# A causal attention layer on 8 cores: x in four lots, an earlier table load, paired score banks, and a mask by GpSimd selects

## The chip, the cores and the metric

The kernel runs on all 8 NeuronCores of one Trainium2 chip. Each core has TensorE (PE, with its weight loads shown apart as PEld), VectorE (DVE), ScalarE (ACT), GpSimd (POOL) and SyncE (SP), which issue their own instructions in order and meet at semaphores. The metric is the device time of the slowest core in microseconds (us), as a median over runs.

## The reference

```python
x = L0_attn_x                                  # (2, 1024, 128) fp32
xn = _layernorm(x, axis=-1)
x = x + attn(xn, WQ, WK, WV, WO) + ffn(xn, kernel, input_scale, kernel_scale, bias)

def attn(x, WQ, WK, WV, WO):                   # 16 heads of 8 columns
    mask = where(triu(ones((S, S)), k=1), -inf, 0.0)
    Q, K, V = heads(x @ WQ), heads(x @ WK), heads(x @ WV)
    score = einsum('bhqd,bhkd->bhqk', Q, K) / sqrt(8) + mask
    score = exp(score - max(score, axis=-1, keepdims=True))
    score = score / sum(score, axis=-1, keepdims=True)
    return merge_heads(einsum('bhqk,bhkd->bhqd', score, V)) @ WO

def ffn(x, ...):                               # 128 -> 128, operands rounded to fp8
    x_q, k_q = fp8(bf16(x) / s_in), fp8(kernel / s_k)
    return bf16(x_q @ k_q * (s_in * s_k)) + bias
```

## The kernel before, in words

Four cores share one of the two sequences: core `share` takes every fourth query (`SQ` = 256 queries as `QT` = 2 tiles of 128, in 8 strips of 32) and all 1024 keys (`KT` = 8 tiles). The host passes the core's queries as `xq` and all positions as `xk` in two halves, so x stands in 10 tiles of 128 positions.

**Front.** x lands in three pieces. DVE takes the statistics of the tiles in two lots (`LOTS`), ACT the root, DVE the reciprocal and the normalisation `xn`; POOL normalises one tile. PE transposes the tiles in three chunks (`turn_x`), ACT copies them (`xnT`), PE projects queries and keys in fp32 (`project`), and ACT and DVE copy the result to `qk`. For the later matmuls `qk` is cut into three bf16 parts: ACT rounds (`cut_part`), POOL takes the residuals (`take_rest`, `take_low`), and 18 DMAs on the SP and ACT queues spread the parts over rows of `qt` and `kr`. Ahead of all that PE runs `WARM` matmuls of 512 columns on zeros.

**Groups.** The 16 heads are taken as 4 groups of 4. For each group there are two passes over the scores.
- A pass: the maxima. PE fills ten banks (`A_BANKS`, each of up to 4 key tiles x 128 keys for a strip of queries) in a ring of three PSUM banks (`max_scores`), and DVE reduces each (`take_max`). Group 0 runs in fp32 from `qk` and `q_first`, the others in bf16 from `kr` and `qt`. Where keys and queries meet on the diagonal, PE adds the mask by a further matmul. In a bank the first two heads use one half of the array's rows and the last two the other; the next bank has them swapped (`half_of`). Behind a group's tenth bank DVE joins the maxima and cuts them in three parts.
- Turn (`turn_max`): PE writes queries and negated maxima into one PSUM bank, ACT (groups 0 to 2) or DVE (group 3) copies it to `qz`.
- Scores: five steps for a group (`STEPS`), each of 256 columns for 4 heads in two banks (`scores`), with the mask added by two or four small matmuls on `bits`; ACT's exponential writes `probs` (`exponentiate`, a ring of `P_RING` = 6). The last step of a group has 128 columns for a head.
- Values: PE multiplies `probs` with V in fp32 (`values`); V has a column of ones, so that the sums come with it. Behind a group's fifth step ACT copies the result (`raw`), PE turns it back (`turn_out`), and DVE divides.

POOL quantises weights and x for the dense product (`quantise`), between which and the end it only adds the bias (`dense_bias`, behind the dense product). Behind the last group: turn, divide, transpose, multiply with WO, add, store.

**Order.** PE's work is written out by hand in `ORDER`, one letter for an operation, and ACT and DVE follow the same list: x turn of the last x tiles, p their projection, v projection of V for half of the keys, A one bank of maxima, T turn of the maxima, S a step of scores, V a step of values, O turn of an output, D dense product. The letters are numbered from 0 below, so A13 is the fourteenth A, and group g has A10g to A10g+9 and steps 5g to 5g+4.

## Time and profile before

| | |
|---|---|
| median of 3 runs | 63.09 us (62.91 to 63.37) |
| the profiled execution | 62.89 us |
| its span on the slowest core, core 1 | 61.4 us (all cores 60.5 to 61.4) |
| busy: PE, DVE, ACT, POOL | 52.5, 39.2, 32.1, 28.6 us |
| share of the last chain: PE, DVE, issue, DMA, ACT | 70%, 8%, 6%, 6%, 5% |

The span runs from the first to the last instruction of a core, and the time of the execution includes what lies around it. Start times in the rows below count from the span's start. The chain is followed back from the last instruction, at each step to what released it.

### The profile page before, as it was taken

How to read it: one execution, taken by the hardware profiler on the slowest of the kernel's cores; microseconds unless marked ns; L12 is line 12 of the kernel's file. 1: busy time of each engine (PE TensorE's matmuls, PEld its weight loads, DVE VectorE, ACT ScalarE, POOL GpSimd, SP SyncE). 2: the span in 40 equal slices, each digit the busy share in tenths (PEclk: the TensorE clock that was granted, in tenths of full speed). 3: DMA queues.
4: the chain of work that ended last, by engine and by line, in shares of the span. 5: the costliest groups of instructions: out<-in, count | busy, mean ns of one | idle time of the engine just before them, and what ended most of it. 6: DMA issues, size and time to landing. Idle time of an engine off the chain costs nothing.

```text
span 61.4 us, 2566 instructions; the slowest of 8 cores (60.5 to 61.4 us)
## 1 busy us (share of the span) xinstructions
PE 52.5 (86%) x952; PEld 28.0 (46%) x952; DVE 39.2 (64%) x119; ACT 32.1 (52%) x50; POOL 28.6 (47%) x43
## 2 busy tenths in 40 slices
PE   0999678599998999939999999999999999994620
PEld 0333145232132787516544655635576667561410
DVE  2508596899709748876898888995497553024230
ACT  0090127644361403975975159763699489962300
POOL 4998040465517487777786888875000003000000
PEclk9999999999999999999999999999999999999998
DMA  0399611043872984000000000000000000000002
GB/s 0 77 281 153 184 27 28 0 106 84 244 208 61 276 204 116 5 11 0 0 11 0 5 11 0 0 11 0 0 11 0 0 5 11 0 0 11 0 0 85
DMA packets 4460, 3.41 MB, mean 56 GB/s; under 512 B 992, under 2 KB 4192, under 8 KB 4448
## 3 DMA queue, kind: packets, MB, share of 16 engines
q1 hardware_dynamic: 3008, 1.97, 13.3%
q10 hardware_dynamic: 1440, 1.28, 7.4%
q8 instruction: 8, 0.13, 0.9%
q14 instruction: 4, 0.03, 0.3%
HBM read 1.15 MB, written 0.13 MB: 21 GB/s over the span
## 4 chain that ended last, share of the span: by engine, by line
PE 70%; DVE 8%; issue 6%; DMA 6%; ACT 5%; DVEq 0%; ACTq 0%
PE ps L742 21%; PE ps L824 17%; PE ps L805 11%; DMA xs<-xq 6%; PE ps L688 4%; PE ps L748 3%; PE ps L667 2%; DVE stats L523 2%; PE ps L783 2%; PE ps L681 2%; PE ps L759 2%; DVE xn L286 2%; PE ps L811 2%; PE ps L867 1%; PE ps L767 1%
## 5 line engine op out<-in xcount | busy, mean ns | idle before, releaser
L577 DVE TENSOR_REDUCE half_max<-ps 128x1 f32<-128x512 f32 (+1 forms) x32 | 20.0, 652 | 5.5 <-PE ps L748 4.6
L492 ACT ACTIVATE probs<-ps 128x1024 f32<-128x1024 f32 (+1 forms) x20 | 17.9, 938 | 4.0 <-PE ps L811 3.8
L824 PE MATMUL ps<-probs,vr 128*32 128x224 f32 (+7 forms) x256 | 11.2, 292 | 0.0
L742 PE MATMUL ps<-kr,qt 64*32 64x512 bf16 (+3 forms) x144 | 9.2, 331 | 1.0 <-ACT qz L502 0.9
L742 PE MATMUL ps<-qk,q_first 64*32 64x512 f32 (+3 forms) x96 | 7.8, 490 | 1.0 <-DVE qk L558 0.7
L805 PE MATMUL ps<-qz,kr 64*128 64x256 bf16 (+7 forms) x128 | 7.5, 225 | 0.1
L657 PE MATMUL ps<-idle 128*128 128x512 bf16 x14 | 5.5, 579 | 1.6 <-DVE idle L512 1.6
L824 PEld LDWEIGHTS ps<-probs,vr 128*32 128x32 f32 x256 | 5.0, 109 | 3.0 <-issue 2.0
L748 PE MATMUL ps<-bits 64*32 64x128 bf16 x128 | 5.6, 216 | 0.0
L385 POOL TENSOR_TENSOR rest<-qk,parts 128x512 f32<-128x512 f32 (+1 forms) x3 | 3.0, 999 | 5.4 <-ACT parts L447 5.4
L805 PEld LDWEIGHTS ps<-qz,kr 64*128 64x128 bf16 x128 | 3.2, 94 | 4.4 <-issue 4.0
L573 DVE TENSOR_REDUCE half_max<-ps 128x2 f32<-128x256 f32 (+1 forms) x8 | 4.4, 556 | 1.2 <-PE ps L748 0.6
L407 POOL TENSOR_TENSOR dense_bias<-dense,bias_sb 128x256 bf16<-128x256 bf16 x1 | 0.7, 667 | 9.2 <-DVE dense L626 9.2
L742 PEld LDWEIGHTS ps<-kr,qt 64*32 64x32 bf16 x144 | 3.0, 89 | 4.3 <-issue 3.0
L811 PE MATMUL ps<-bits 64*128 64x64 bf16 x64 | 4.3, 189 | 0.0
L742 PEld LDWEIGHTS ps<-qk,q_first 64*32 64x32 f32 x96 | 2.2, 105 | 4.5 <-issue 4.4
L657 PEld LDWEIGHTS ps<-idle 128*128 128x128 bf16 x14 | 1.9, 138 | 4.8 <-issue 4.6
L389 POOL TENSOR_TENSOR parts<-rest,parts 128x512 bf16<-128x512 f32 (+1 forms) x3 | 3.0, 992 | 2.2 <-ACT parts L447 2.2
L344 POOL MEMSET kr<- 128x4096 f32 x1 | 3.5, 3511 | 0.4 <-POOLq L871 0.4
L748 PEld LDWEIGHTS ps<-bits 64*32 64x32 bf16 x128 | 3.3, 93 | 0.8 <-issue 0.6
L429 ACT ACTIVATE xnT<-ps 128x512 f32<-128x512 f32 (+1 forms) x3 | 1.6, 526 | 3.8 <-PE ps L667 3.8
L502 ACT ACTIVATE qz<-ps 128x512 bf16<-128x512 f32 x3 | 1.8, 591 | 3.4 <-PE ps L767 3.4
(89 smaller groups left out, 74.1 us busy)
## 6 DMA issues: line engine op xcount, KB each, us to landing
kr<-parts SPq DMA_DIRECT2D x8, 128.0 KB, 2.7
kr<-parts ACTq DMA_DIRECT2D x4, 128.0 KB, 3.0
xs<-xk ACTq DMA_DIRECT2D x1, 256.0 KB, 3.8
w_sb<-w_in ACTq DMA_DIRECT2D x2, 128.0 KB, 5.1
xs<-xk SPq DMA_DIRECT2D x1, 256.0 KB, 5.8
qt<-parts SPq DMA_DIRECT2D x4, 64.0 KB, 2.4
xs<-xq SPq DMA_DIRECT2D x1, 128.0 KB, 3.7
qt<-parts ACTq DMA_DIRECT2D x2, 64.0 KB, 2.7
```

The source lines that it names most:

```text
L344: pool.memset(kr[:].rearrange("p n a t -> p (n a t)").bitcast(fp32), BF16_ONES).then_inc(rows_set, 1)
L385: pool.tensor_tensor(rest[:, CUTS[n]], qk[:, CUTS[n]], parts[:, 0, CUTS[n]], ALU.subtract).then_inc(rest_ready, 1)
L389: pool.tensor_tensor(parts[:, 2, CUTS[n]], rest[:, CUTS[n]], parts[:, 1, CUTS[n]], ALU.subtract).then_inc(part_ready[2], 1)
L492: act.activation(probs[:, n % P_RING, :].rearrange("p (b c) -> p b c", b=2)[:, :, 0:used], ps_scores[:, n % S_RING, :, 0:used], ACT.Exp, s ...
L573: return dve.tensor_reduce(flat[:, ends[0]:ends[1] + 1:ends[1] - ends[0]], bank[:, 0:2 * 128 * pieces[0][3]].rearrange("p (u k) -> p u k", ...
L577: last = dve.tensor_reduce(flat[:, at:at + 1], bank[:, col:col + 128 * tiles], AX.X, ALU.max, negate=True)
L657: pe.matmul(ps[:, 7, :], idle[:, 0:128], idle[:], start=True, stop=True)
L742: last = pe.matmul(bank[STRIP * n:STRIP * (n + 1), col:col + tiles * 128], queries, keys, start=(m == 0), stop=not masked and m == len(pie ...
L748: last = pe.matmul(bank[STRIP * n:STRIP * (n + 1), col:col + 128], strip_eye[rows, 0:STRIP], mask[rows, :], start=False, stop=col == maske ...
L805: pe.matmul(banks[:, h, at:at + width(t)], tile_keys(2 * g + a, t)[rows], qz[rows, 2 * g + a, STRIP * t:SQ], start=(at == 0), stop=False, ...
L811: last = pe.matmul(banks[:, h, col:col + 2 * width(t)].rearrange("p (a q) -> p a q", a=2)[:, :, 0:STRIP], mask[rows, :], strip_eye[rows, 0 ...
L824: last = pe.matmul(ps_out[32 * j:32 * j + 32, STRIP * t:SQ], vr[:, t, VC * (J * g + j):VC * (J * g + j) + VW], probs[:, n % P_RING, at:at ...
```

## The change

- **x in four lots.** The second piece of x is split into two of two tiles, so `LOTS` has 2, 2, 2 and 4 tiles; statistics, root, reciprocal, normalisation, transposes, projection and copy go lot by lot. All copies of `qk` are ACT's; DVE's copy of half of the keys is gone. POOL normalises another tile. The loads stand in another order on the SP and ACT queues. DVE computes the dense scales (`take_factors`) after A3 instead of before A0. `WARM` goes from 14 to 9.
- **Exp table ahead of V.** ACT's first exponential, which loads the table, stands ahead of its last two key DMAs and of the copies of V. The copy of V's first half becomes two instructions.
- **Order.** A new `ORDER`, with A banks mostly in pairs.
- **Selects.** In steps 10 to 17 PE adds no mask. POOL sets the masked probabilities to zero behind the exponential by `affine_select` on the diagonal strips (`mask_probs`), and `values` waits for that. `probs` is laid out with a pitch of 256 for each head, so that one select reaches all four heads. So that the mask is the same on every core, the host shifts the keys by 3 - share positions; the first tile then begins with up to three repeats of row 0, whose V and ones are set to zero by the column `valid`. POOL's `dense_bias` stands behind the selects of step 16.

```diff
 ORDER = (
-    "AAxAApAAAAAAvAAvATAAASAASASAAVSAVSAVAAVTAVAASASAAVSASAVAVATS"
-    "AVSAASVAASSVVTOSOSVSDVVSSVVSVOVVO"
+    "AAxAApAAAAAAvAAAvTAASAASAASAASVAAVVAASVTVAASAASAASVAAVSAAVST"
+    "VVAASASAASVSVTSDVSVOVSSVOOSVSVVVO"
 )
-WARM = 14
+FACTORS_AFTER = ("A", 0, 3)
+WARM = 9
+LOTS = [(0, QT), (QT, 2), (QT + 2, 2), (QT + KT // 2, KT // 2)]
-LOTS = [range(0, QT + KT // 2), range(QT + KT // 2, NT)]
-POOL_TILES = [QT + 3]
+POOL_TILES = [QT + 1]
+SELECTED = range(10, 18)
+PAIR = 256
+BIAS_AFTER = 16
...
+            def mask_probs(n):
+                each = probs[:, n % P_RING, :].rearrange("p (n c) -> p n c", n=J)
+                pool.wait_ge(probs_ready, n + 1)
+                if n % NSTEP == 1:
+                    pool.affine_select(out=each[:, :, 0:2 * STRIP], in_=each[:, :, 0:2 * STRIP], pattern=[[0, 4], [0, 2], [SHARE, STRIP]],
+                                       compare_op=ALU.is_ge, fill=0.0, base=SHARE - 1, channel_multiplier=-1).then_inc(probs_masked, 1)
+                    return
+                for col, _ in step_pieces(n % NSTEP):
+                    diagonal = each[:, :, col:col + STRIP]
+                    last = pool.affine_select(out=diagonal, in_=diagonal, pattern=[[0, 4], [SHARE, STRIP]], compare_op=ALU.is_ge,
+                                              fill=0.0, base=SHARE - 1, channel_multiplier=-1)
+                last.then_inc(probs_masked, 1)
...
+            for n in SELECTED:
+                mask_probs(n)
+                if n == BIAS_AFTER:
+                    pool.wait_ge(bank_free, FREED[UNIT_AT["dense", 0]])
+                    pool.tensor_tensor(dense_bias[:], dense[:], bias_sb[:].unsqueeze(1).broadcast_to([128, QT, D]),
+                                       ALU.add).then_inc(bias_added, 1)
...
             take_std(0)
+            take_std(1)
             take_xnT(0)
+            take_std(2)
+            take_qk(0)
             take_xnT(1)
-            take_qk(0)
-            take_std(1)
             cut_part(0, 0)
+            take_xnT(2)
             take_qk(1)
+            cut_part(1, 0)
+            take_qk(2)
+            take_std(3)
             cut_part(0, 1)
-            cut_part(1, 0)
...
             cut_part(1, 2)
+            act.activation(warm[:], eps[:], ACT.Exp).then_inc(table_loaded, 1)
             spread_keys(act, 1, 1)
...
-            act.activation(warm[:], eps[:], ACT.Exp).then_inc(table_loaded, 1)
...
+                if n in SELECTED:
+                    pe.wait_ge(probs_masked, n + 1 - SELECTED[0])
+                else:
+                    pe.wait_ge(probs_ready, n + 1)
```

On ACT, before, from the last rounding of the keys (`parts<-rest`) to the first exponential. `warm` is the table load's instruction, `kr<-parts` are the key DMAs, `vr` the copies of V, `qz` the copy of T0's bank.

```order
L447 ACTIVATE parts<-rest 128x512 [waits rest_ready]
L301 DMA kr<-parts 16x8x512 [waits part_ready1]
L301 DMA kr<-parts 16x8x512
L451 ACTIVATE vr<-ps 128x4x16x8 [waits vr_set,v_ready]
L451 ACTIVATE vr<-ps 128x4x16x8 [waits v_ready]
L476 ACTIVATE warm<-eps 128x1
L502 ACTIVATE qz<-ps 128x512 [waits bank_ready]
L492 ACTIVATE probs<-ps 128x1024 [waits scores_ready] x4
```

The same place after.

```order
L469 ACTIVATE parts<-rest 128x512 [waits rest_ready]
L502 ACTIVATE warm<-eps 128x1
L310 DMA kr<-parts 16x8x512 [waits part_ready1]
L310 DMA kr<-parts 16x8x512
L476 ACTIVATE vr<-ps,consts 128x16x8 [waits vr_set,v_ready,consts_loaded]
L477 ACTIVATE vr<-ps 128x3x16x8
L479 ACTIVATE vr<-ps 128x4x16x8 [waits v_ready]
L533 ACTIVATE qz<-ps 128x512 [waits bank_ready]
L522 ACTIVATE probs<-ps 128x1024 [waits scores_ready] x4
```

`warm` has moved ahead of two key DMAs and of all copies of V.

On PE, before, from step 11 of the scores on (S11, V9, A38, A39). `ps<-qz,kr` are scores, `ps<-probs,vr` values, `ps<-kr,qt` an A bank, `ps<-bits` a mask.

```order
L805 MATMUL ps<-qz,kr 128x32 [waits probs_ready]
L805 MATMUL ps<-qz,kr 128x32 x3
L805 MATMUL ps<-qz,kr 128x224 x4
L811 MATMUL ps<-bits 128x64 x2
L811 MATMUL ps<-bits 128x2x32 x2
L824 MATMUL ps<-probs,vr 32x128 [waits probs_ready]
L824 MATMUL ps<-probs,vr 32x128 x3
L742 MATMUL ps<-kr,qt 32x128 [waits bank_free]
L742 MATMUL ps<-kr,qt 32x128 x7
L748 MATMUL ps<-bits 32x128 x8
L742 MATMUL ps<-kr,qt 32x256 [waits bank_free]
L742 MATMUL ps<-kr,qt 32x256 x7
L748 MATMUL ps<-bits 32x128 x8
```

After, from step 11 on (S11, A38, A39, S12).

```order
L835 MATMUL ps<-qz,kr 128x32 [waits probs_ready]
L835 MATMUL ps<-qz,kr 128x32 x3
L835 MATMUL ps<-qz,kr 128x224 x4
L772 MATMUL ps<-kr,qt 32x128 [waits bank_free]
L772 MATMUL ps<-kr,qt 32x128 x7
L778 MATMUL ps<-bits 32x128 x8
L772 MATMUL ps<-kr,qt 32x256 [waits bank_free]
L772 MATMUL ps<-kr,qt 32x256 x7
L778 MATMUL ps<-bits 32x128 x8
L835 MATMUL ps<-qz,kr 128x64 [waits probs_ready]
L835 MATMUL ps<-qz,kr 128x64 x3
L835 MATMUL ps<-qz,kr 128x192 x4
```

The masks behind the scores are gone, those behind A banks are not, and V9 has moved ahead of step 10, where it stands behind V8.

On POOL, after, from the last instruction of `quantise` on; before, `dense_bias` follows it directly.

```order
L392 TENSOR_TENSOR x_fp<-f_c,f_a 128x256
L405 AFFINE_SELECT probs<-probs 128x4x32 [waits probs_ready]
L400 AFFINE_SELECT probs<-probs 128x4x64 [waits probs_ready]
L405 AFFINE_SELECT probs<-probs 128x4x32 [waits probs_ready]
L405 AFFINE_SELECT probs<-probs 128x4x32
L405 AFFINE_SELECT probs<-probs 128x4x32 [waits probs_ready]
L405 AFFINE_SELECT probs<-probs 128x4x32
L405 AFFINE_SELECT probs<-probs 128x4x32 [waits probs_ready] x2
L400 AFFINE_SELECT probs<-probs 128x4x64 [waits probs_ready]
L436 TENSOR_TENSOR dense_bias<-dense,bias_sb 128x256 [waits bank_free]
L405 AFFINE_SELECT probs<-probs 128x4x32 [waits probs_ready]
L405 AFFINE_SELECT probs<-probs 128x4x32
```

Eleven selects stand on POOL's queue, and `dense_bias` between those of step 16 and those of step 17.

## Rows read from the trace of the kernel before

**Rows 1.** The page: busy times, two groups of part 5, one DMA issue of part 6.

```profile
PE 52.5 (86%) x952; PEld 28.0 (46%) x952; DVE 39.2 (64%) x119; ACT 32.1 (52%) x50; POOL 28.6 (47%) x43
...
L577 DVE TENSOR_REDUCE half_max<-ps 128x1 f32<-128x512 f32 (+1 forms) x32 | 20.0, 652 | 5.5 <-PE ps L748 4.6
...
kr<-parts ACTq DMA_DIRECT2D x4, 128.0 KB, 3.0
```

**Rows 2.** Stretches of core 1: length, busy (count) of PE, PEld, DVE, ACT, POOL, then clock, DMA.

```profile
7.20:12.09 4.89, 3.14 (x12) 1.82 (x13) 4.03 (x19) 2.31 (x7) 1.51 (x2) 1.00 0.14 29
12.09:21.93 9.84, 9.52 (x134) 3.79 (x134) 7.04 (x16) 3.86 (x7) 5.19 (x5) 1.00 0.60 161
21.93:27.36 5.43, 4.35 (x65) 3.00 (x59) 4.62 (x11) 3.17 (x5) 4.27 (x9) 1.00 0.30 79
27.36:47.44 20.08, 20.06 (x544) 11.29 (x544) 16.17 (x40) 13.89 (x18) 11.95 (x20) 1.00 0.01 4
47.44:55.60 8.16, 7.97 (x188) 5.09 (x184) 2.92 (x13) 6.07 (x8) 0.67 (x1) 1.00 0.01 3
```

**Rows 3.** The chain at the front: start, us, what.

```profile
9.57 0.61 ACT xnT L429
...
12.09 1.41 PE ps L742 x16
```

**Rows 4.** Timeline, DVE at the front; in brackets the idle time before and its releaser.

```profile
4.82 1.26 DVE L523 BATCH_NORM_STATS2 stats<-xs 128x6 f32<-128x128 f32 x6 [2.20 <-DMA xs<-xq]
...
7.18 0.19 DVE L535 RECIPROCAL rstd<-std 128x6 f32<-128x6 f32 x1 [0.50 <-ACT std L424]
```

**Rows 5.** The chain around the Exp table load, then four masks, a lone A, a pair with masks.

```profile
25.23 0.36 ACT L476
...
25.59 0.93 issue
...
26.73 0.50 ACT qz L502
...
28.99 0.06 PE ps L811 x4
...
38.80 0.33 PE ps L742 x4
...
43.80 0.30 PE ps L742 x4
44.09 0.08 PE ps L748 x8
```

**Rows 6.** Timeline, PE: the A bank behind the table load.

```profile
27.36 0.34 PE L742 MATMUL ps<-kr,qt 64*32 64x384 bf16 x4 [0.94 <-ACT qz L502]
```

**Rows 7.** POOL's groups by form: count, busy us, mean ns, idle before.

```profile
L377 POOL TENSOR_SCALAR f_a<-f_c 128x128 f32<-128x128 f32 x1 | 0.3, 303 | 0.2 <-issue 0.2
...
L377 POOL TENSOR_SCALAR f_a<-f_c 128x256 f32<-128x256 f32 x1 | 0.4, 406 | 0.2 <-issue 0.2
...
L363 POOL TENSOR_SCALAR f_b<-f_c 128x128 f32<-128x128 f32 x1 | 0.6, 638 | 0.2 <-issue 0.2
...
L363 POOL TENSOR_SCALAR f_b<-f_c 128x256 f32<-128x256 f32 x1 | 1.1, 1066 | 0.2 <-issue 0.2
...
L407 POOL TENSOR_TENSOR dense_bias<-dense,bias_sb 128x256 bf16<-128x256 bf16 x1 | 0.7, 667 | 9.2 <-DVE dense L626 9.2
```

**Rows 8.** Timeline of the tail, ACT and PE.

```profile
46.19 1.94 ACT L492 ACTIVATE probs<-ps 128x1024 f32<-128x1024 f32 x2
...
53.67 0.64 PE L824 MATMUL ps<-probs,vr 128*32 128x64 f32 x16
...
55.60 0.45 ACT L485 ACTIVATE raw<-ps 128x128 f32<-128x128 f32 x2 [0.98 <-PE ps L824]
```

**Rows 9.** The warm-up matmuls, core 1 and then core 4.

```profile
1.60 5.53 PE L657 MATMUL ps<-idle 128*128 128x512 bf16 x14 [1.60 <-DVE idle L512]
...
1.61 5.86 PE L657 MATMUL ps<-idle 128*128 128x512 bf16 x14 [1.61 <-DVE idle L512]
```

More of the change, by code:

```diff
@@ L93 @@
 _at = 0
-for _name, _width in (("eye", 128), ("heads", J // 2)):
+for _name, _width in (("eye", 128), ("heads", J // 2), ("valid", 1)):
     CONSTS[_name] = slice(_at, _at + _width)
@@ L123, in step_pieces, with pair_width @@
         pieces.append((at, t))
-        at += 2 * width(t)
+        at += width(t)
     return pieces
-def step_width(step):
-    return 2 * sum(width(t) for t in STEPS[step])
+def pair_width(step):
+    return sum(width(t) for t in STEPS[step])
 def plan():
@@ L279, in proj, with lot @@
         def proj(n):
-            return ps[:, ([Q_BANK] + K_BANKS)[n], 0:CHUNKS[n][1] * 128]
+            return ps[:, PROJ_BANKS[n], 0:LOTS[n][1] * 128]
+        def lot(n):
+            return slice(128 * LOTS[n][0], 128 * sum(LOTS[n]))
         strip_eye, mask, ident = (bits[:, 64 * n:64 * (n + 1)].bitcast(bf16) for n in range(3))
@@ L288, in load_x @@
         def load_x(eng, n, src):
-            first, tiles = CHUNKS[n]
+            first, tiles = LOTS[n]
             eng.dma_start(xs[:, first:first + tiles, :], src).then_inc(x_loaded[n], 16)
@@ L421, in take_std @@
             def take_std(n):
-                tiles = slice(LOTS[n].start, LOTS[n].stop)
+                tiles = slice(LOTS[n][0], sum(LOTS[n]))
                 act.wait_ge(var_ready, n + 1)
@@ L515, in _, with take_stats @@
             dve.memset(qt[:].rearrange("p a t -> p (a t)").bitcast(u32), 0).then_inc(qt_zero, 1)
-            def take_stats(tiles):
-                for t in tiles:
-                    for c, (first, _) in enumerate(CHUNKS):
-                        if t == first:
-                            dve.wait_ge(x_loaded[c], 16)
+            def take_stats(n):
+                dve.wait_ge(x_loaded[n], 16)
+                for t in range(LOTS[n][0], sum(LOTS[n])):
                     last = dve.bn_stats(stats[:, t, :], xs[:, t, :])
-                return last
+                last.then_inc(stats_ready, 1)
             def take_moments(n):
                 dve.wait_ge(stats_ready, n + 1)
-                for t in LOTS[n]:
+                for t in range(LOTS[n][0], sum(LOTS[n])):
                     last = dve.bn_aggr(moments[:, t, :], stats[:, t, :])
@@ L532, in take_rstd, with normalise @@
             def take_rstd(n):
-                tiles = slice(LOTS[n].start, LOTS[n].stop)
+                tiles = slice(LOTS[n][0], sum(LOTS[n]))
                 dve.wait_ge(std_ready, n + 1)
                 dve.reciprocal(rstd[:, tiles], std[:, tiles]).then_inc(rstd_ready, 1)
-            def normalise(n, tiles):
+            def normalise(n):
                 dve.wait_ge(rstd_ready, n + 1)
-                for t in tiles:
+                for t in range(LOTS[n][0], sum(LOTS[n])):
                     if t not in POOL_TILES:
                         normalise_tile(dve, t).then_inc(xn_ready, 1)
-            take_stats(LOTS[0]).then_inc(stats_ready, 1)
+            take_stats(0)
             take_moments(0)
+            take_stats(1)
             take_rstd(0)
-            normalise(0, LOTS[0])
-            take_stats(LOTS[1]).then_inc(stats_ready, 1)
+            normalise(0)
             take_moments(1)
+            take_stats(2)
+            take_moments(2)
+            take_rstd(1)
+            normalise(1)
+            take_rstd(2)
+            normalise(2)
             dve.wait_ge(consts_loaded, 16)
@@ L659, in turn_x @@
             def turn_x(n):
-                first, tiles = CHUNKS[n]
+                first, tiles = LOTS[n]
                 for i in range(tiles):
@@ L898, in core_bits @@
     r = np.arange(STRIP)
-    after = p[None, :] > SHARE * r[:, None] + share
+    after = p[None, :] > SHARE * r[:, None] + SHARE - 1
     b = np.zeros((3, 128, 128), np.float32)
```

136 lines of the change are left out of this document (67 added, 69 removed).

## The prediction

> **What bounds the kernel now.** I read the page's line of busy times first [rows 1]: TensorE (PE) is busy for 86% of the span, the others for 47 to 64%. A share is an average, so I cut the span into stages [rows 2]. From 7.20 to 12.09 PE is busy for 3.14 of 4.89 us: there the chain runs through x, its normalisation, the transposes and the first projections. From 12.09 (first score bank of head group 0) to 21.93 it is busy for 9.52 of 9.84, from 27.36 to 47.44 for all of it, and in the tail from 47.44 for 7.97 of 8.16. The one hole is in 21.93 to 27.36, 1.08 us. So PE's queue sets the end, and what counts is: when it starts (12.09), the hole, how long its queue is, and whether other engines keep up if it gets shorter. The reader should see in [rows 2] too that VectorE (DVE) is busy for 16.17 of the 20.08 us of the long stage: once PE is faster than that by 4 us, DVE is the bound. All rows are of core 1, the slowest; its span of 61.4 belongs to a run of 62.89 us, 1.5 us lying around the span.
>
> Below, A is a bank of score maxima, S a step of scores, V a step of values, T a turn of the maxima, O a turn of the output, D the dense product; A13 is the fourteenth A.
>
> **Start of PE's queue.** Now: x for the queries lands at 4.72, the chain goes through ScalarE's (ACT) copy of the turned keys (9.57, 0.61 us), two projections of 256 columns and DVE's copy of the last keys to A0 at 12.09 [rows 3]. DVE does 6 statistics in 1.26 us, and waits 0.50 for ACT's root before it takes the reciprocal (0.19) and normalises [rows 4]. With lots of two tiles DVE fills that wait with the next lot's statistics, and pays two more reciprocals; its last key tile of the first half comes about 0.1 us earlier. Then ACT copies 256 columns instead of 512 (about 0.4 instead of 0.6) and PE projects 256. Against it: both key copies now stand in ACT's queue, and the second behind a rounding of the residual (0.40 at its size) which itself waits for GpSimd (POOL). Worked through in that order the second copy ends at 11.5 to 11.75, so A0 starts at 11.65 to 11.9. I take a gain of 0.3, with 0 and 0.6 as ends; the upper one needs x to land earlier because the first two transfers are smaller. The statistics of the second half now stand behind this work on DVE, but A0 and A1 cover them.
>
> **The hole.** The chain shows it: behind ACT's copy of V the Exp table load from 25.23 (0.36 and 0.93 us of chain), its first use and the copy qz at 26.73 [rows 5]. PE had nothing for 0.94 us before the next A at 27.36 [rows 6]. With the table loaded before the V copies, ACT pays the load and its first use earlier, at about 20.3 to 21.8, while it waits for V. What is queued behind it there is two key transfers: they go out from about 21.9 on and land 3.0 us later [rows 1], the second by 25.5; the first bank that needs them is A16 at 26.4. So the load is hidden, with 0.9 us to spare; each us beyond that would hold A16 by as much. What is late next: the banks of A10 to A12, which DVE reads at about 0.65 us each [rows 1]. T0 cannot start before A10's bank is read (24.5), A14 not before A12's (25.5). The hole of 0.94 goes, and PE runs to DVE's pace here.
>
> **Length of PE's queue.** Three edits.
> - Steps 10 to 17 lose their mask matmuls: four cost 0.06 [rows 5], and 26 go: 26 x 0.015 = 0.39 us, 14 of them (0.2) before T3.
> - The order pairs the A banks. A lone A takes 0.33 us of the chain, two together with their masks 0.30 + 0.08 = 0.38 [rows 5], because neighbours use opposite halves of the array. From T0 on the 27 banks stand in 18 runs now and in 14 then: 4 x 0.28 = 1.1 us. Values and scores change their runs by one or none.
> - Ring of three banks: the second of a pair needs the bank that was read three units before. Following the new order with 0.65 us of DVE for a bank of 512 and 0.42 to 0.55 for the smaller ones, A13, A14, A18 and A20 wait for DVE.
> Put end to end, 0.3 + 0.94 + 0.2 + 1.1 would bring T3 from 47.44 to 44.9. Following each bank's wait it comes at 46.05: of 2.5 us, 1.1 goes back to waits for DVE and, at V11, for POOL. Gain at T3: 1.4.
>
> **The selects.** No row shows one. V10 to V17 now wait for POOL, which waits for ACT. One select covers 128 elements a partition (10, 14, 15), two of them stand in steps 12, 13 and 17, and 11 and 16 have one of 256. The nearest rows are POOL's own instructions with one input [rows 7]: 0.303 and 0.406 us for a multiplication of 128 and 256 elements, 0.638 and 1.066 for a clamp of the same. A select compares, so it is dearer than the multiplication, but has no second arithmetic step; I take 0.40 and 0.55, and keep 0.30/0.41 and 0.64/1.07 as ends. Below nothing it can't be. The Trainium skill (GPSIMD Engine Reference, Performance pitfalls for Q7 kernels) puts a compare-and-select body at 1.03 to 2.03 cycles an element; by that, on the fixed part of the multiplication rows (0.20), a select of 128 would be an estimate of 0.31 to 0.42 us and the end would come out 0 to 0.4 us earlier than my sum.
> POOL is done with the fp8 work 9.2 us before dense_bias today [rows 7], near 42.3, so the selects find it free: exp10 ends at about 43.7, V10 comes at 44.4. Until T3 only V11 waits (0.1).
> The tail is where it counts. An exponential follows another after 0.97 us (1.94 for two) [rows 8]. From T3 at 46.05: S14, D, V12, S15 at 47.7, V13, O0, V14, S16 at 49.35. Exp16 runs from 50.0 to 50.97, exp17 to 51.93. Select 16: 51.07 to 51.62. Behind it on POOL stands dense_bias, 0.667 us [rows 7], to 52.29, and only then the two selects of step 17, to 53.09. PE is through S19 at 52.65 and waits: V17 at 53.15, and V17, V18, V19 take 1.5 us (53.67 to 55.60 today, less an O of about 0.4 between) to the last copy, which starts at 54.65 instead of 55.60 [rows 8]. Nothing behind it changes.
>
> **Sum.** 55.60 - 54.65 = 0.95 us less. 62.89 - 0.95 = 61.94 for the profiled execution. The median of the runs shown is 0.20 above that execution: 62.1.
>
> **Warm-up matmuls: cover that goes.** 14 become 9. They start 0.43 us apart (512 columns, the lower level of 1.2 GHz) until the clock rises to 2.4 GHz. On core 1 the 14 took 5.53 us instead of 14 x 0.43 = 6.0, so it rose near 6.4, on core 4 (5.86 us) near 7.1 [rows 9]. Nine end at 5.4, and PE then idles until about 6.7. My sum assumes that the clock is up by the first transposes as it is now. The profile's column of the granted clock reads 1.00 all the time and doesn't show this; the spacing does. The Trainium skill (TensorE: Matmul & The Clock Gate, Part 1) says that the clock starts at the lower level and rises after sustained activity; the trace agrees, and a later rise is one of the rivals below.
>
> **Rivals.**
> - Slower, by the selects. If a select costs what a clamp does (0.64/1.07), select 16 ends at 52.1, dense_bias at 52.8, step 17 at 54.1, and steps 11 to 13 push V11 to V13 and T3's followers by 0.6 more: the last copy starts at about 56.2. 62.89 + 0.6 + 0.2 = 63.7. It decides from 0.6 us a select on. For it: POOL's two-operation rows; against it: the casts and multiplications at 0.3.
> - Faster than forecast. At 0.30/0.41 V17 waits hardly at all, S19 ends at 52.65 and the copy starts at 54.15: 62.89 - 1.45 + 0.2 = 61.6.
> - The clock stays at the lower level on one core or more through the transposes and projections. PE's 3.14 us of work between 7.20 and 12.09 [rows 2] would double, most of it under other work: +0.7 on A0, so 62.8. If it lasts through the first banks (1.41 us for two at the upper level [rows 3]), add over 2 more: 65. For it: the two rise times above. Against it: the transposes start earlier, and PE's gaps from 7.2 to 12.09 don't bring the clock down today.
> - The middle gives nothing. The hole is only moved, DVE or the later key transfers holding A14 to A18, and pairing gains nothing since DVE's pace rules: T3 only 0.7 earlier. 62.7, no change that a measurement tells.
>
> **Chances.** Forecast 0.42; slow selects 0.17; faster 0.13; clock 0.13; middle gives nothing 0.15. About 1% (0.63 us) is what a measurement of this kernel tells from no change. Faster by more: the forecast nearly whole (0.40), the faster case 0.13, edges of the rest 0.07: 0.60. Within: 0.21. Slower: 0.19, slow selects and the long clock case. The range from 61.3 to 63.8 leaves out the lowest of the fast case and the clock that stays down for long.
>
> **What would show it.** A0 near 11.8 on the slowest core; no hole ahead of S0, T0 to S0 without a table load; T3 near 46; selects of 0.3 to 0.65 us; the last wait of PE ahead of V17, released by POOL; last copy 9 us behind T3 or less. It is wrong if transposes of the x tiles take twice as long (clock), if V11 to V13 wait for POOL by more than 0.3 each, or if the banks wait for DVE for more than 1.5 us in all.

## The result and the profile after

The changed kernel is slower: 65.22 us in the median (64.91 to 65.91) against 63.06 us of the kernel before beside it on the same chip. The ratio is 1.033, with 1.023 to 1.043 as its 95% interval. Forecast were 62.1 us, with 61.3 to 63.8 as range. The profiled execution took 65.45 us. Medians here are over all executions, ratios leave out those in which one of the chip's two dies ran slow as a whole, so the two can differ by some tenths of a per cent.

The spans of its cores come first. In each line: core, span, mean granted clock of TensorE.

```profile
core 0: 62.3 us, clock 0.992
core 1: 60.0 us, clock 0.981
core 2: 62.5 us, clock 0.970
core 3: 59.8 us, clock 0.994
core 4: 61.3 us, clock 0.930
core 5: 61.6 us, clock 0.972
core 6: 63.9 us, clock 0.912
core 7: 61.6 us, clock 0.943
```

Before, the eight spans lay between 60.5 and 61.4 us. Now they are up to 4.1 us apart, and two are shorter than any was. A core's program does the same work as its neighbour's, so the question is what differs between core 6 and core 3. The page of core 6 answers to [rows 1]: the busy times, the row of the granted clock, and the reductions.

```profile
PE 52.4 (82%) x921; PEld 27.5 (43%) x921; DVE 39.8 (62%) x120; ACT 33.6 (53%) x55; POOL 32.5 (51%) x55
...
PEclk9999955555569999999999999999999999999996
...
L611 DVE TENSOR_REDUCE half_max<-ps 128x1 f32<-128x512 f32 (+1 forms) x32 | 19.6, 651 | 5.9 <-PE ps L778 3.5
```

DVE's reductions are as they were (651 ns, before 652). PE has 31 matmuls less (26 masks and 5 warm-ups) and is busy just as long as before. The clock row tells why: one slice is 1.6 us, and from the sixth to the twelfth the granted clock is about half. Windows of core 6 put numbers on it (columns as in [rows 2]).

```profile
7.00:12.00 5.00, 3.70 (x10) 2.12 (x10) 3.10 (x17) 2.93 (x10) 1.69 (x3) 0.63 0.25 59
12.00:18.00 6.00, 5.67 (x36) 1.61 (x36) 3.97 (x8) 1.86 (x5) 2.58 (x3) 0.50 0.38 100
18.00:20.50 2.50, 2.50 (x34) 1.05 (x34) 1.44 (x5) 0.90 (x2) 0.36 (x1) 0.89 0.60 153
```

Core 6 comes down to 1.2 GHz within the first window, is there for the whole second, and is up at 2.4 again for most of the third. Two timelines of PE show what that does to each instruction. Core 6:

```profile
1.61 3.71 PE L693 MATMUL ps<-idle 128*128 128x512 bf16 x9 [1.61 <-DVE idle L543]
6.19 0.56 PE L703 MATMUL ps<-consts,xn 128*128 128x128 f32 x2 [0.87 <-DVE xn L295]
7.37 0.67 PE L710 MATMUL ps<-xnT,w_sb 128*128 128x256 f32 x2 [0.62 <-ACT xnT L457]
7.88 0.27 PE L703 MATMUL ps<-consts,xn 128*128 128x128 f32 x1
8.42 0.87 PE L703 MATMUL ps<-consts,xn 128*128 128x128 f32 x3 [0.27 <-POOL xn L295]
9.49 2.05 PE L710 MATMUL ps<-xnT,w_sb 128*128 128x256 f32 x4 [0.20 <-ACT xnT L457]
12.16 2.16 PE L772 MATMUL ps<-qk,q_first 64*32 64x512 f32 x16 [0.62 <-ACT qk L461]
```

Core 3, the same program:

```profile
5.88 0.62 PE L703 MATMUL ps<-consts,xn 128*128 128x128 f32 x2 [0.81 <-DVE xn L295]
...
8.98 1.25 PE L710 MATMUL ps<-xnT,w_sb 128*128 128x256 f32 x4 [0.35 <-ACT xnT L457]
10.89 1.29 PE L772 MATMUL ps<-qk,q_first 64*32 64x512 f32 x16 [0.66 <-ACT qk L461]
12.99 0.30 PE L703 MATMUL ps<-consts,xn 128*128 128x128 f32 x1 [0.81 <-DVE xn L295]
13.62 0.81 PE L703 MATMUL ps<-consts,xn 128*128 128x128 f32 x3 [0.33 <-DVE xn L295]
```

Four projection matmuls take 2.05 us on core 6 and 1.25 on core 3, the banks of A0 and A1 2.16 and 1.29. Both cores idle for 0.8 to 0.9 us behind the ninth warm-up matmul (they end at 5.32 and 5.07). The pair A0, A1 is the best probe of the clock: on all eight cores of the kernel before it takes 1.41 us ([rows 3] for one of them), and in the changed kernel 1.29 on three cores and 1.74 to 2.16 on cores 0, 2, 4, 5 and 6.

The cores differ in how they come to the lower level, and the slowest one does so in a way that is easily missed:

- **Up, then down again (cores 4 and 6).** Their nine warm-ups take 3.73 and 3.71 us, against 4.00 us on cores 0, 1, 2, 5 and 7, so the last of them already run at 2.4 GHz. The first transposes and projections run there too: on core 6 above they take 0.56 and 0.67 us. Then the clock falls, with short waits of PE behind the warm-ups (0.87 us), ahead of the first projections (0.62) and between transposes (0.27). From 5 to 8 us the clock reads 1.00 on core 6, from 8 to 9 us 0.65, and the three transposes that start at 8.42 take 0.87 us, where core 3's take 0.57.
- **Never up in the front (cores 0, 2 and 5).** Their first two projections take 1.19 us instead of 0.67, the four after them 2.04. Their first two banks still take 1.74 to 2.16 us.
- **Up late (cores 1 and 7).** Two first transposes take 0.76 and 0.77 us instead of 0.56 to 0.63, the projections behind them 0.67 as at 2.4 GHz. Core 7 loses its clock later, behind A1: its A2 and A3 take 2.37 us instead of 1.64.

So six of eight cores pay for a lower clock somewhere between 6 and 19 us. Cores 1 and 3, which don't once they are up, are the two with the short spans.

For the rest I use marks on each core's timeline: the first transpose of x (X), A0, the second half of T0 and of T3 (for T3 0.3 us behind the point that the prediction names), and the last raw copy.

| core | X | A0 | A0 to T0 | T0 to T3 | T3 to raw copy | raw copy |
|---|---|---|---|---|---|---|
| before, core 3 | 7.83 | 11.95 | 13.05 | 22.60 | 7.87 | 55.47 |
| changed, core 3 | 5.88 | 10.89 | 13.72 | 20.72 | 8.59 | 53.92 |
| changed, core 6 | 6.19 | 12.16 | 14.92 | 22.12 | 8.67 | 57.87 |
| changed, 14 warm-ups, core 3 | 6.91 | 11.39 | 13.72 | 21.10 | 8.62 | 54.83 |
| before, 9 warm-ups, core 7 | 7.97 | 13.29 | 13.95 | 23.98 | 7.86 | 59.08 |
| residual held back, core 3 | 6.07 | 11.29 | 12.63 | 21.32 | 8.63 | 53.87 |

Core 6 loses 1.27 us to core 3 up to A0 and 1.20 from there to T0, where the clock is low. The 1.40 between T0 and T3 is not the clock, which reads 1.00 there; 0.71 of it is one gap on core 6's PE that the profile puts down to nothing, and 0.32 a second one like it:

```profile
32.40 0.31 PE L835 MATMUL ps<-qz,kr 64*128 64x160 bf16 x3 [0.71 <-issue]
```

A second thing can be seen on core 3, whose clock is up, in the 0.81 and 0.33 us for which PE waits above. Those are the last four tiles of x. DVE and POOL at that time:

```profile
11.55 2.44 DVE L295 TENSOR_SCALAR xn<-xs,moments,rstd 128x128 f32<-128x128 f32 x4 [0.34 <-DVE rstd L564]
11.61 1.15 POOL L411 TENSOR_TENSOR rest<-qk,parts 128x512 f32<-128x512 f32 x1 [1.65 <-ACT parts L469]
12.72 0.67 POOL L415 TENSOR_TENSOR parts<-rest,parts 128x256 bf16<-128x256 f32 x1
```

The first of DVE's four normalisations by itself (the second takes 0.71 us, the last two 0.34 and 0.33):

```profile
11.55 1.30 DVE L295 TENSOR_SCALAR xn<-xs,moments,rstd 128x128 f32<-128x128 f32 x1 [0.34 <-DVE rstd L564]
```

And the kernel before, where POOL starts its large residual when DVE is nearly through:

```profile
11.72 1.10 DVE L286 TENSOR_SCALAR xn<-xs,moments,rstd 128x128 f32<-128x128 f32 x4
...
12.67 1.17 POOL L385 TENSOR_TENSOR rest<-qk,parts 128x512 f32<-128x512 f32 x1 [0.93 <-ACT parts L447]
```

The same four instructions take 1.10 us before and 2.44 now, and the excess lies where POOL subtracts two tensors in SBUF: POOL's two subtractions end at 12.76 and 13.39, and DVE's first two normalisations 0.08 us behind the one and the other, which is so on all eight cores. The Trainium skill (GPSIMD Engine Reference, Key points) says that GpSimd shares its SBUF interfaces with VectorE, and that DVE instructions in a two-port mode or with two inputs in SBUF collide with it. The trace agrees that the two collide, as a normalisation of 0.34 us takes 1.30; it doesn't show in which mode DVE ran.

The selects, by form, on core 3's POOL (count, busy, mean ns):

```profile
L405 POOL TENSOR_SCALAR_AFFINE_SELECT probs<-probs 128x128 f32<-128x128 f32 x9 | 2.9, 331 | 3.9 <-ACT probs L522 3.9
...
L400 POOL TENSOR_SCALAR_AFFINE_SELECT probs<-probs 128x256 f32<-128x256 f32 x2 | 0.9, 452 | 1.9 <-ACT probs L522 1.9
```

And the tail of core 3, which answers to [rows 8]:

```profile
47.19 0.39 PE L835 MATMUL ps<-qz,kr 64*128 64x256 bf16 x4 [0.41 <-DVE qz L319]
...
50.96 0.67 POOL L436 TENSOR_TENSOR dense_bias<-dense,bias_sb 128x256 bf16<-128x256 bf16 x1
...
51.59 0.78 POOL L405 TENSOR_SCALAR_AFFINE_SELECT probs<-probs 128x128 f32<-128x128 f32 x2
...
52.51 1.30 PE L858 MATMUL ps<-probs,vr 128*32 128x64 f32 x40 [0.42 <-POOL probs L405]
53.92 0.45 ACT L515 ACTIVATE raw<-ps 128x128 f32<-128x128 f32 x2 [1.00 <-PE ps L858]
```

A select of 128 elements takes 0.33 us, one of 256 0.45. V17 waits 0.42 us for POOL, where `dense_bias` stands ahead of the last two selects.

### The profile page after: what moved, and what is told of

Same layout as the page of the kernel before. It is cut to its first block, busy times and chain, and to the rows that moved or that the text cites. A ratio compares the mean times of both kernels' runs of the same rounds, so it can differ in the third digit from the quotient of the medians.

```text
span 63.9 us, 2535 instructions; the slowest of 8 cores (59.8 to 63.9 us)
## 1 busy us (share of the span) xinstructions
PE 52.4 (82%) x921; PEld 27.5 (43%) x921; DVE 39.8 (62%) x120; ACT 33.6 (53%) x55; POOL 32.5 (51%) x55
## 3 DMA queue, kind: packets, MB, share of 16 engines
HBM read 1.15 MB, written 0.13 MB: 20 GB/s over the span
## 4 chain that ended last, share of the span: by engine, by line
PE 64%; issue 10%; DVE 6%; DMA 5%; ACT 4%; POOL 3%; POOLq 1%; SPq 1%; DVEq 0%; ACTq 0%
PE ps L772 20%; PE ps L858 13%; PE ps L835 9%; DMA xs<-xk 5%; PE ps L710 5%; PE ps L717 3%; PE ps L778 3%; PE ps L703 2%; PE ps L789 2%; DVE xn L295 2%; PE ps L797 2%; ACT probs L522 2%; PE ps L901 1%; POOL xn L295 1%; DVE stats L552 1%
## 5 line engine op out<-in xcount | busy, mean ns | idle before, releaser
L858 PE MATMUL ps<-probs,vr 128*32 128x256 f32 (+7 forms) x256 | 11.3, 292 | 0.7 <-POOL probs L405 0.4
L772 PE MATMUL ps<-qk,q_first 64*32 64x512 f32 (+3 forms) x96 | 8.7, 642 | 0.9 <-ACT qk L461 0.6
L772 PE MATMUL ps<-kr,qt 64*32 64x512 bf16 (+3 forms) x144 | 8.0, 330 | 0.2
L405 POOL TENSOR_SCALAR_AFFINE_SELECT probs<-probs 128x128 f32<-128x128 f32 x9 | 2.9, 333 | 5.2 <-ACT probs L522 5.2
L693 PE MATMUL ps<-idle 128*128 128x512 bf16 x9 | 3.7, 589 | 1.6 <-DVE idle L543 1.6
L710 PE MATMUL ps<-xnT,w_sb 128*128 128x256 f32 (+1 forms) x8 | 4.1, 625 | 0.8 <-ACT xnT L457 0.8
L295 DVE TENSOR_SCALAR xn<-xs,moments,rstd 128x128 f32<-128x128 f32 x9 | 4.0, 496 | 0.7 <-DVE rstd L564 0.3
L703 PE MATMUL ps<-consts,xn 128*128 128x128 f32 x10 | 3.1, 397 | 1.3 <-DVE xn L295 1.0
L461 ACT ACTIVATE qk<-ps 128x256 f32<-128x256 f32 (+1 forms) x4 | 1.8, 438 | 4.0 <-PE ps L710 4.0
L457 ACT ACTIVATE xnT<-ps 128x256 f32<-128x256 f32 (+1 forms) x4 | 1.7, 436 | 3.6 <-PE ps L703 3.6
```

What stands on the lines that cost most here:

```text
L295: return eng.tensor_scalar(xn[:, t, :], xs[:, t, :], moments[:, t, 0:1], rstd[:, t:t + 1], ALU.subtract, ALU.mult)
L693: pe.matmul(ps[:, 7, :], idle[:, 0:128], idle[:], start=True, stop=True)
L703: last = pe.transpose(ps[:, TURN_BANKS[n], i * 128:(i + 1) * 128], xn[:, first + i, :], const("eye"))
L710: pe.matmul(proj(n), w_sb[:, min(n, 1), :], xnT[:, lot(n)], start=True, stop=True).then_inc(projected, 1)
L772: last = pe.matmul(bank[STRIP * n:STRIP * (n + 1), col:col + tiles * 128], queries, keys, start=(m == 0), stop=not masked and m == len(pie ...
L858: last = pe.matmul(ps_out[32 * j:32 * j + 32, STRIP * t:SQ], vr[:, t, VC * (J * g + j):VC * (J * g + j) + VW], probs[:, n % P_RING, at:at ...
```

## The experiments

Each ratio is against the kernel before, run on the same chip, with its 95% interval; two versions are compared by their ratios, as not all ran on one chip. The theories are two: the clock (nine warm-up matmuls don't bring it up or don't keep it up), and the work itself (POOL's residual beside DVE, the selects, the order).

**Fourteen warm-up matmuls in the changed kernel.**

```diff
-WARM = 9
+WARM = 14
```

> The changed kernel with 14 warm-up matmuls instead of 9, all else as changed. Theory C (clock): with 9, some cores do the transposes, the projections and the first score banks at 1.2 GHz, which costs the slowest core some 3 to 4 us; with 14 every core is up by then. The cores that were up in the profiled run had spans of 59.8 and 60.0 us, but there 9 warm-up matmuls left the first transposes free to start at 5.9, and 14 end at 7.1 to 7.6; so 61.5 to 62.5 us, A0 at 11.5 to 12.3 on every core, T0 to the end as on the cores that were up. Theory M (the order, the selects or the lots make it slow, and clock is a by-thing): 64 us or more, at most 1 us below the changed kernel.

Measured: 63.43 us, ratio 0.9995 (0.9951 to 1.0039); spans 60.5 to 61.6 us. A0 and A1 take 1.29 us on all eight cores. Once up, the clock stays up on all eight until behind the last raw copy. One number takes the whole loss away, 3.3%, and the rest of the change is worth nothing. The table's fourth row shows how that comes about on core 3: 0.56 us won up to A0, 0.67 lost to T0, 1.50 won to T3, 0.75 lost in the tail. That leaves 0.64, but core 3 is the best of the eight, and it wasn't the slowest before. In the mean over the eight cores 0.10 us are won up to A0, 0.70 lost to T0, 1.29 won to T3 and 0.74 lost in the tail, which leaves nothing. And the 1.06 us which core 3 had won up to A0 with nine are half gone: the transposes (6.9 to 7.2 us on seven of the eight) now stand behind the warm-ups, which end at 7.07 on core 3.

**Nine warm-up matmuls in the kernel before.**

```diff
-WARM = 14
+WARM = 9
```

> The kernel before with 9 warm-up matmuls instead of 14, all else as before. Theory C: this alone makes it slower by 2 to 4 us, 65 to 67 us, with the transposes and projections of half of the cores at twice their time. Theory M: the kernel before starts its transposes later and in one go, and 5 warm-up matmuls fewer change less than 0.6 us: 62.5 to 63.7.

Measured: 66.37 us, 1.0445 (1.0361 to 1.0530). The pair A0, A1 takes 2.30 us on six cores and 1.43 on two, where all had 1.41. Core 7 is the slowest; its PE:

```profile
1.60 3.43 PE L657 MATMUL ps<-idle 128*128 128x512 bf16 x9 [1.60 <-DVE idle L512]
7.97 1.76 PE L667 MATMUL ps<-consts,xn 128*128 128x128 f32 x6 [2.93 <-DVE xn L286]
...
13.29 2.30 PE L742 MATMUL ps<-qk,q_first 64*32 64x512 f32 x16 [0.68 <-DVE qk L558]
```

So the cost is none of the new front's; in the kernel before it is larger still. Core 7's nine warm-ups take 3.43 us, less than on any other core, so its clock had risen. It then pauses for 2.93 us, and its six transposes take 1.76 us instead of 1.50, its banks 2.30.

**Twelve.**

```diff
-WARM = 9
+WARM = 12
```

> The changed kernel with 12 warm-up matmuls: they end at 6.7 if the clock stays down, about when x is turned on the late cores. Theory C: between 9 and 14; most cores are up in time, one in eight perhaps is not: 61.5 to 64, with more spread from run to run than with 14. Theory M: as the changed kernel, 65.

Measured: 64.5 us (63.74 to 65.68), with a spread that allows no ratio. In the profiled execution the pair takes 1.29 us on all cores, and the transposes start between 5.89 and 6.92. But core 7, the slowest there (62.2 us), loses its clock behind A1, as it does with nine: its A2 and A3 take 2.37 us instead of 1.64. So twelve didn't keep every core up, and what they cost in the time stays open.

**Ten, and the pauses filled.** Three matmuls on zeros stand between the front's steps.

```diff
-WARM = 9
+WARM = 10
...
             turn_x(0)
+            pe.matmul(ps[:, 5, :], idle[:, 0:128], idle[:], start=True, stop=True)
...
+            pe.matmul(ps[:, 5, 0:256], idle[:, 0:128], idle[:, 0:256], start=True, stop=True)
             project(1)
...
+            pe.matmul(ps[:, 5, :], idle[:, 0:128], idle[:], start=True, stop=True)
```

> The changed kernel with 10 warm-up matmuls and three more on zeros in PE's gaps: one of 512 columns behind the transposes of the queries, one of 256 ahead of the key projections, one of 512 ahead of A0 (they write a bank that A1 overwrites). Theory C: the transposes start early and PE is kept at work in the gaps, so cores that were missed by the warm-up come up before A0 or in it: 61.5 to 63.5. Theory M: 65 or a little more, since PE gets work.

Measured: 63.87 us, 1.0018 (0.9964 to 1.0072). All cores have A0 and A1 at 1.29 us. That isn't the clock held up everywhere, as with fourteen: on core 1 A2 and A3 take 2.37 us, and on core 4, the slowest, the transposes come late (7.36) and four projections still take 2.04 us:

```profile
7.36 0.56 PE L703 MATMUL ps<-consts,xn 128*128 128x128 f32 x2 [1.33 <-DVE xn L295]
...
10.51 2.04 PE L710 MATMUL ps<-xnT,w_sb 128*128 128x256 f32 x4
...
13.18 1.29 PE L775 MATMUL ps<-qk,q_first 64*32 64x512 f32 x16 [0.20 <-ACT qk L461]
```

All runs from here on have fourteen warm-ups unless it is said. They ask why the changed kernel with its clock up gains nothing.

**POOL's large residual held back** until DVE has normalised all x tiles.

```diff
             def take_rest(...):
+                if n == 1:
+                    pool.wait_ge(xn_ready, NT - len(POOL_TILES))
```

> The changed kernel with 14 warm-up matmuls, and POOL's subtraction on the first half of the keys waits until VectorE has normalised the last x tiles. Theory P (the two engines hold each other up: in the changed kernel a normalisation of 128x128 that meets POOL's two-input subtraction takes 1.30 us instead of 0.34, and four take 2.4 us instead of 1.1): the four take 1.1 to 1.3 us again, TensorE's wait behind A1 shrinks from 0.81 + 0.33 to under 0.3, T0 comes 0.5 to 1.0 us earlier, 62.6 to 63.0. Rival (the normalisations are slow for another cause, such as late transfers): they stay at 2.4 us, and the key parts come 1 us later: 63.4 to 64.

Measured: 62.03 us, 0.9785 (0.9737 to 0.9834). Core 3:

```profile
11.97 1.12 DVE L295 TENSOR_SCALAR xn<-xs,moments,rstd 128x128 f32<-128x128 f32 x4 [0.34 <-DVE rstd L566]
...
12.52 1.01 PE L705 MATMUL ps<-consts,xn 128*128 128x128 f32 x4
...
13.29 1.16 POOL L413 TENSOR_TENSOR rest<-qk,parts 128x512 f32<-128x512 f32 x1 [2.92 <-DVE xn L295]
```

One added wait is worth 2.1%. DVE is back at 1.12 us for four tiles, PE's 0.81 and 0.33 us behind A1 are gone, and the stretch from A0 to T0 falls from 13.72 to 12.63 (13.72 to 12.52 in the mean over the cores). POOL does the same subtraction 1.2 us later. That is nearly free: on two cores PE now waits 0.23 and 0.36 us for the key transfers ahead of A10, and on no core did it with fourteen alone.

**A third bank ahead of the transposes**, as cover for DVE instead.

```diff
-    "AAxAApAAAAAAvAAAvTAASAASAASAASVAAVVAASVTVAASAASAASVAAVSAAVST"
+    "AAAxApAAAAAAvAAAvTAASAASAASAASVAAVVAASVTVAASAASAASVAAVSAAVST"
```

> The changed kernel with 14 warm-up matmuls and A2 ahead of the transposes of the last x tiles (AAAx for AAx). Theory F (the front loses 0.7 us between A0 and T0 to VectorE's late normalisation of those tiles, on which TensorE waits 0.81 + 0.33 us): A2 fills the wait, and T0 comes 0.3 to 0.8 us earlier: 62.6 to 63.1. Rival: VectorE is late with the banks anyway, so A3 waits for bank 0 instead: no change, 63.4.

Measured: 63.5 us, 1.0045 (1.0014 to 1.0077), against 0.9995 without. PE of core 3:

```profile
14.00 0.30 PE L703 MATMUL ps<-consts,xn 128*128 128x128 f32 x1 [0.19 <-DVE xn L295]
...
15.95 0.63 PE L772 MATMUL ps<-qk,q_first 64*32 64x512 f32 x4 [0.51 <-DVE half_max L611]
```

The first wait is smaller (0.19), and a new one of 0.51 us stands ahead of the fourth bank, which needs bank 0 of the ring: DVE reads it only when it has normalised. The wait has moved; DVE's delay is what costs.

**The Exp table behind V again.**

```diff
-            act.activation(warm[:], eps[:], ACT.Exp).then_inc(table_loaded, 1)
             spread_keys(act, 1, 1)
...
+            act.activation(warm[:], eps[:], ACT.Exp).then_inc(table_loaded, 1)
```

> The changed kernel with 14 warm-up matmuls and the Exp table loaded behind the copies of V, as before. Theory H (the hole of 0.94 us went by this edit): 0.7 to 1.2 us slower than warm14, 64.1 to 64.6, with a wait of TensorE ahead of S0. Rival (VectorE's pace sets T0 to S2 anyway): under 0.3.

Measured: 64.33 us, 1.0185 (1.0142 to 1.0229), 1.9% or 1.2 us above the same with the table early. The hole is back on core 3:

```profile
25.02 1.28 ACT L506 ACT_TABLE_LOAD   x1
...
27.14 0.39 PE L835 MATMUL ps<-qz,kr 64*128 64x256 bf16 x4 [1.23 <-ACT qz L533]
```

T0 to T3 takes 22.53 us there, 21.10 with the table early. Of the parts tried by themselves, the early table is the one that clearly pays.

**The order of before.** All else as changed.

```diff
-    "AAxAApAAAAAAvAAAvTAASAASAASAASVAAVVAASVTVAASAASAASVAAVSAAVST"
-    "VVAASASAASVSVTSDVSVOVSSVOOSVSVVVO"
+    "AAxAApAAAAAAvAAvATAAASAASASAAVSAVSAVAAVTAVAASASAAVSASAVAVATS"
+    "AVSAASVAASSVVTOSOSVSDVVSSVVSVOVVO"
```

> The changed kernel with 14 warm-up matmuls and the order of the kernel before; all else as changed. Theory R (pairing the banks is worth 1.1 us at most, some of which goes to waits for VectorE): 0.4 to 1.2 us slower than warm14. Rival (VectorE's pace rules, pairing gains nothing): within 0.3.

Measured: 63.62 us, 1.0039 (1.0002 to 1.0075), against 0.9995 (0.9951 to 1.0039). On core 3 T0 to T3 takes 21.75 us, 0.65 more than with pairs; T3 to the raw copy 8.48, 0.14 less. In the mean over the cores the middle is 0.46 longer. The pairing is worth half a microsecond at most, and the intervals of the two times overlap by a little, so the time alone doesn't show it.

**No selects.** The mask goes back to matmuls in all steps, `dense_bias` directly behind the dense product.

```diff
-SELECTED = range(10, 18)
+SELECTED = ()
...
-            for n in SELECTED:
-                mask_probs(n)
-                if n == BIAS_AFTER:
-                    pool.wait_ge(bank_free, ...)
-                    pool.tensor_tensor(dense_bias[:], ...)
+            pool.wait_ge(bank_free, ...)
+            pool.tensor_tensor(dense_bias[:], ...)
```

> The changed kernel with 14 warm-up matmuls and no step selected: TensorE adds all masks again, values wait for the exponential alone, dense_bias right behind the dense product. Theory Q: the 26 mask matmuls cost 0.4 us and come back, the wait ahead of V17 (0.42) and the one ahead of V11 go: within 0.3 of warm14. Rival (the selects are the gain of the change): 0.4 to 0.8 slower. Rival (they are a loss): 0.5 faster.

Measured: 62.85 us, 0.9943 (0.9895 to 0.9991). T3 to the raw copy takes 8.31 to 8.32 us on all eight cores instead of 8.62 to 8.63: in the tail the selects as placed cost 0.31 us more than the masks. The intervals of the two times overlap.

**`dense_bias` one step earlier.** The selects stay.

```diff
-BIAS_AFTER = 16
+BIAS_AFTER = 15
```

> The changed kernel with 14 warm-up matmuls, and POOL's dense_bias behind the selects of step 15 instead of 16. Theory Q (POOL's queue holds V17): dense_bias (0.67 us) moves into POOL's idle time before step 16, so the selects of step 17 begin when exp17 ends; V17 waits no more than 0.1 instead of 0.42 us: 0.3 to 0.4 us less than warm14, 62.9 to 63.2. Rival: ScalarE's exponentials set the tail and V18 waits instead: no change.

Measured: 62.88 us, 0.9958 (0.9933 to 0.9982). POOL and PE of core 3's tail:

```profile
50.00 0.67 POOL L436 TENSOR_TENSOR dense_bias<-dense,bias_sb 128x256 bf16<-128x256 bf16 x1
...
52.29 0.57 POOL L405 TENSOR_SCALAR_AFFINE_SELECT probs<-probs 128x128 f32<-128x128 f32 x2 [0.46 <-ACT probs L522]
...
53.01 1.32 PE L858 MATMUL ps<-probs,vr 128*32 128x64 f32 x40
```

The wait of 0.42 us ahead of V17 is gone, and T3 to the raw copy takes 8.31 to 8.32 us on all eight cores, as without selects. So it was the place of `dense_bias` that made them lose in the tail, and rid of it they cost and give nothing that a time shows. The gain in the time itself, 0.4%, is within the two intervals.

**The two repairs together, with and without selects.**

```diff
 # rest held back, and
-BIAS_AFTER = 16
+BIAS_AFTER = 15
```

> 14 warm-up matmuls, dense_bias behind the selects of step 15, and POOL's subtraction behind the normalisations. If both theories hold they add up: 0.3 + 0.7 below warm14, 62.2 to 62.6. If P falls: as bias15, 63 or above.

Measured: 61.99 us, 0.9763 (0.9699 to 0.9827).

```diff
 # rest held back, and
-SELECTED = range(10, 18)
+SELECTED = ()
```

> 14 warm-up matmuls, no selects, and POOL's subtraction behind the normalisations. If P holds: 0.7 below noselect, 62.2 to 62.6, and level with bias15_rw, since the selects gain as much at the masks as they lose in waits.

Measured: 61.81 us (61.77 to 62.18), 0.9759 (0.9714 to 0.9804), the fastest version: 2.4% below the kernel before, 5.5% below the changed one by the quotient of the two ratios. The two versions can't be told apart, again, nor from the 0.9785 of the residual held back alone.

**The residual held back, nine warm-ups.**

```diff
-WARM = 14
+WARM = 9
```

> The changed kernel with its 9 warm-up matmuls and POOL's subtraction behind the normalisations, all else as changed. If the two causes are independent: 1.3 us less than the changed kernel's 65.2, so 63.5 to 64.3, with the transposes and projections of some cores at twice their time. If the wait behind A1 is what keeps the clock down, it comes near rest_waits: 62 to 62.8.

Measured: 63.85 us, 1.0155 (1.0049 to 1.0261). A0 and A1 take 1.80 to 2.16 us on six of eight cores. Nine cost 3.8% here, 3.3% without the wait; the wait gives 1.7% with nine and 2.1% with fourteen. As far as these intervals tell, the two losses add.

**Sixteen**, with the residual held back and the earlier `dense_bias`.

```diff
-WARM = 14
+WARM = 16
```

> bias15_rw with 16 warm-up matmuls instead of 14. If 14 still leave a core at the lower clock in some executions, 16 narrow the spread and give 61.6 to 61.9; if not, they only delay the transposes on the cores that stay at the lower level longest, by up to 0.4 us: 62.0 to 62.4.

Measured: 62.77 us, 0.9909 (0.9867 to 0.9950), 1.5% above fourteen. The clock is up in both. A0 starts at 11.84 us in the mean over the cores instead of 11.54, which is 0.30 of it. Another 0.49 us are lost between A0 and T0 (12.91 instead of 12.42), 0.45 of them in one wait for the key transfers ahead of A10. Seven of the eight cores have it, with 0.26 to 1.11 us; with fourteen none has. Core 5:

```profile
22.73 0.72 PE L774 MATMUL ps<-kr,qt 64*32 64x512 bf16 x12 [1.11 <-DMA kr<-parts]
```

Why the transfers land late there is not shown. Core 5's A0 is no later than with fourteen (11.14 and 11.23 us), so the two more warm-ups are not shown to be the cause of its 1.11 us.

## Why the prediction was wrong

The prediction failed in its step on the warm-up matmuls: "My sum assumes that the clock is up by the first transposes as it is now." The sum put this term at nothing, and it decides the sign of the result: with fourteen the ratio is 0.9995, with nine 1.033, and the kernel before loses 4.4% by the same number. The step had two halves, and both failed. The clock was not up by the first transposes on cores 0, 1, 2, 5 and 7. On core 6, which set the time of the profiled execution, it was up by then, and it fell afterwards, near 8.4 us, between two transposes; core 4 did the same.

- **The clock, priced as a rival at 0.13.** The mechanism stood there, with 62.8 us where it ends ahead of the banks and 65 where it lasts through the first. It lasted; the time was 65.22. That 65 is so near is in part luck: the rival has 0.7 us up to A0 and over 2 in the banks, and core 6 lost 1.27 us to core 3 up to A0, 1.20 from there to T0, and 1.40 more behind T0 where the clock was up. My case against it was that PE's gaps between 7.20 and 12.09 us don't bring the clock down in the kernel before. They don't there, behind fourteen warm-ups; behind nine, core 6's clock fell, with gaps of 0.27 to 0.87 us ahead of it. My other reading was from two cores, where the clock rose near 6.4 and 7.1 us, later than nine warm-ups last. The other six of the same trace differ: core 2's fourteen warm-ups take 4.55 us and core 3's 4.78, so there it rose within the first nine. Nor is the moment a core's own: core 3's fourteen take 4.78 us in the kernel before and 5.46 in the changed one with fourteen. With eight cores, of which the slowest counts, a risk on each is nearly a certainty for the time, and I had given it the chance of a mishap on one.
- **"The statistics of the second half now stand behind this work on DVE, but A0 and A1 cover them."** They cover them at DVE's old speed (1.10 us for four normalisations), not at 2.44. The key copies of the first half end earlier now, so POOL's large residual starts as DVE begins. I had counted each engine's time and never asked which instructions of DVE and POOL would now run at once. It is worth 0.67 us between A0 and T0 against the kernel before and 2.1% of the time when mended; no rival named it.
- **Start of the queue: 0.3 forecast, with 0 and 0.6 as ends.** Core 3 gained 1.06 us with nine warm-ups and 0.56 with fourteen; in the mean over the cores it was 0.10 with fourteen, and with nine the slowed cores made it a loss of 0.20. Core 3's 1.06 is outside my range. Its first transposes start at 5.88 us instead of 7.83; with fourteen the warm-ups themselves stand in the way.
- **The hole.** Right in place, and nearly in size: 0.94 us forecast, and putting the table back costs 1.2 us.
- **Length of the queue and what waits for DVE.** A0 to T3 was forecast as 34.55 us by the marks used here (35.65 less the hole, masks and pairs, plus the waits) and took 34.44 on core 3. That is luck in two ways. Two errors cancel inside it: the front lost 0.67 us that I hadn't seen, and the stretch from T0 to T3 was quicker by 1.88 us than before, more than the 1.1 that I had for all of A0 to T3. And core 3 is the quickest: with fourteen warm-ups the mean over the cores is 35.05. The pairing alone, put at 1.1 us with its share of the waits to come off, measured 0.65 in the middle and 0.3 in the time.
- **The selects.** 0.40 and 0.55 us forecast, 0.33 and 0.45 measured, inside the prediction's second estimate of 0.31 to 0.42 us for the smaller one; V17 waits 0.42 us for POOL where 0.5 was forecast. The rival "slow selects" was wrong, as the rows of the multiplication (0.303, 0.406) are nearer than those of the clamp.
- **The tail.** T3 to the last copy 8.3 us forecast by the same mark, 8.59 measured. Missing was a wait of 0.41 us ahead of S15 for DVE's cast of the turned bank, which the new order has put too close, and 0.19 for ACT's raw copy. Against 7.87 us before, the tail gives back half of what the middle wins.

A core whose clock is up shows what the other terms come to: core 3's last copy starts at 53.92 us, against a forecast of 54.65, since its earlier start outweighs DVE's loss beside POOL. That core didn't set the time.

Not settled: how many warm-ups are enough between ten and fourteen, since with twelve one core still lost its clock and the time gave no ratio; why the clock comes up at different moments, on different cores and on one core from run to run; why the key transfers land later with sixteen; and the single gaps of PE of 0.5 to 0.8 us which the trace puts down to nothing.

## What to carry over

- Warm-up matmuls have two tasks: the clock has to rise in them, and it has to outlast the waits behind them until the real work is dense. Read the rise from the spacing of the warm-ups on every core and in more than one execution, and take the latest; then look at the first transposes, projections and banks of every core for one that slows down again. Cutting warm-ups doesn't bring the start forward by what it seems to, since the clock is then paid for in the projections and the first banks.
- When an edit moves an engine's work forward, list what now runs beside it, instruction by instruction. DVE's normalisation and a POOL subtraction of two SBUF tensors, each harmless, met because the front got quicker.
- The work behind which a new wait on POOL stands matters as much as the price of the new instruction: 0.67 us of bias addition ahead of the last selects cost 0.31 us of tail on every core, the selects themselves nothing that could be measured.
